# Computing K and V from one pass over the transposed activations, in blocks of 2048 rows

## The diff under test

The passes for K and V are merged. Each block is loaded once, in 2048 rows: the short slot is one half, the long slot two. Each step has eight matmuls, K and V in turn for each 512 rows, into PSUM columns 0 to 2047 (K) and 2048 to 4095 (V). The load buffers shrink from 4096 to 2048 columns. Two further lines change: a constant `KVDEPTH` that nothing reads, and a tuple in attention that is written in another way with the same value.

```diff
-        xnt = [EB2(nc.sbuf_tensor(f"xntB{i}", [128, SLOT_E[1]], BF16)) for i in range(2)]
+        xnt = [EB2(nc.sbuf_tensor(f"xntB{i}", [128, 2048], BF16)) for i in range(2)]
...
-            for which, (wofs, dst) in enumerate(((0, kt_s[s]), (128, vt_tmp[s]))):
-                first_mm = True
+            for half in range(e_s // 2048):
+                r0h = row0 + 2048 * half
                 for j in range(32):
                     pb = j % 2
-                    dl = P.emit(("sync", "scalar")[pb], lambda e, jj=j, p_=pb, r0=row0, es=e_s: e.dma_start_transpose(
-                        xnt[p_][:, 0:es], xnh[r0:r0 + es, 128 * jj:128 * (jj + 1)]),
+                    dl = P.emit(("sync", "scalar")[pb], lambda e, jj=j, p_=pb, r0=r0h: e.dma_start_transpose(
+                        xnt[p_][:, 0:2048], xnh[r0:r0 + 2048, 128 * jj:128 * (jj + 1)]),
                         waits=[("v", vcast), ("t", mm_done)], incs=[(f"bX{pb}", 16)])
-                    for ch in range(e_s // 512):
-                        mm_done = P.emit("tensor", lambda e, jj=j, p_=pb, c_=ch, wo_=wofs: e.matmul(
+                    for ch in range(4):
+                        P.emit("tensor", lambda e, jj=j, p_=pb, c_=ch: e.matmul(
                             pbig[:, 512 * c_:512 * (c_ + 1)],
-                            wkv_bf[:, 256 * jj + wo_:256 * jj + wo_ + 128],
+                            wkv_bf[:, 256 * jj:256 * jj + 128],
                             xnt[p_][:, 512 * c_:512 * (c_ + 1)],
                             start=(jj == 0), stop=(jj == 31)),
                             waits=[P.dw(f"bX{pb}")], incs=[("t", 1)])
+                        mm_done = P.emit("tensor", lambda e, jj=j, p_=pb, c_=ch: e.matmul(
+                            pbig[:, 2048 + 512 * c_:2048 + 512 * (c_ + 1)],
+                            wkv_bf[:, 256 * jj + 128:256 * jj + 256],
+                            xnt[p_][:, 512 * c_:512 * (c_ + 1)],
+                            start=(jj == 0), stop=(jj == 31)),
+                            incs=[("t", 1)])
...
-                            pp_free[ppi_p] = [("t", av), ("v", ac)]
+                            pp_free[ppi_p] = [("t", av), last_ac[i_p]]
```

More of the change, by code:

```diff
@@ L27 @@
 WCOEF = 36.0
+KVDEPTH = 4
 QSCALE = 128.0 ** -0.5
@@ L381, in build_nc @@
                             waits=[P.dw(f"bX{pb}")], incs=[("t", 1)])
+                        mm_done = P.emit("tensor", lambda e, jj=j, p_=pb, c_=ch: e.matmul(
[4 more added lines that the diff above has]
+                            incs=[("t", 1)])
                 wv = ws = 0
-                for ch in range(e_s // 512):
+                for ch in range(4):
                     if ch % 2 == 0:
-                        wv = P.emit("vector", lambda e, c_=ch, d_=dst: e.tensor_copy(
-                            out=d_[:, 512 * c_:512 * (c_ + 1)],
+                        wv = P.emit("vector", lambda e, c_=ch, s_=s, hf=half: e.tensor_copy(
+                            out=kt_s[s_][:, 2048 * hf + 512 * c_:2048 * hf + 512 * (c_ + 1)],
                             in_=pbig[:, 512 * c_:512 * (c_ + 1)]),
                             waits=[("t", mm_done)], incs=[("v", 1)])
-                    else:
-                        ws = P.emit("scalar", lambda e, c_=ch, d_=dst: e.copy(
-                            d_[:, 512 * c_:512 * (c_ + 1)],
+                        wv = P.emit("vector", lambda e, c_=ch, s_=s, hf=half: e.tensor_copy(
+                            out=vt_tmp[s_][:, 2048 * hf + 512 * c_:2048 * hf + 512 * (c_ + 1)],
+                            in_=pbig[:, 2048 + 512 * c_:2048 + 512 * (c_ + 1)]),
+                            waits=[("t", mm_done)], incs=[("v", 1)])
+                    else:
+                        ws = P.emit("scalar", lambda e, c_=ch, s_=s, hf=half: e.copy(
+                            kt_s[s_][:, 2048 * hf + 512 * c_:2048 * hf + 512 * (c_ + 1)],
                             pbig[:, 512 * c_:512 * (c_ + 1)]),
+                            waits=[("t", mm_done)], incs=[("s", 1)])
+                        ws = P.emit("scalar", lambda e, c_=ch, s_=s, hf=half: e.copy(
+                            vt_tmp[s_][:, 2048 * hf + 512 * c_:2048 * hf + 512 * (c_ + 1)],
+                            pbig[:, 2048 + 512 * c_:2048 + 512 * (c_ + 1)]),
                             waits=[("t", mm_done)], incs=[("s", 1)])
```

## The computation

```python
xn = _layernorm(x, axis=-1)                       # x: (4, 4096, 4096)
q = (xn @ Wq).reshape(b, s, 32, 128)
kv = xn @ Wkv                                     # Wkv: (4096, 256)
k, v = (kv[..., :128], kv[..., 128:])
scores = einsum('bqhd,bkd->bhqk', q, k) * 128 ** -0.5 + slopes * (kpos - qpos)
attn = softmax(where(causal, scores, -inf))
s = einsum('bhqk,bkd->bqhd', attn, v).reshape(b, s, h) @ Wo
w = qweight * scales + scaled_zeros
g = silu(einsum('bsi,oi->bso', xn, w) + bias)
x = x + s * g
```

## Where the time went without the edit

| what | value |
|---|---|
| time, median of 2 runs | 8225.15 us (8174.34 to 8275.95) |
| profiled execution, its own time | 8208.59 us |
| its span, slowest core (core 7) | 8207.0 us |
| other cores' spans | 8158.4 to 8191.1 us |
| TensorE matmul, busy | 4498.3 us (55%) |
| VectorE, busy | 2495.7 us (30%) |
| ScalarE, busy | 1802.7 us (22%) |
| chain that ended last: DMA into xntB | 8% of the span |
| chain that ended last: matmuls of line 376 | 4% of the span |

### One profiled run, no edit

How to read it: one execution, slowest core, us unless ns; L and a number is a source line. 1 busy time by engine, 2 the same in 40 slices (tenths; PEclk the granted TensorE clock), 3 DMA queues, 4 the chain that set the end, 5 groups by cost and what they waited for, 6 DMA issues and landing times.

```text
span 8207.0 us, 55954 instructions; the slowest of 8 cores (8158.4 to 8207.0 us)
## 1 busy us (share of the span) xinstructions
PE 4498.3 (55%) x18152; PEld 1783.8 (22%) x18152; DVE 2495.7 (30%) x3355; ACT 1802.7 (22%) x2712; POOL 0.2 (0%) x4
## 2 busy tenths in 40 slices
PE   0001333327776982201666689699666678968940
PEld 0000001103332432200111234244221123433410
DVE  4442000001110014423878800000588893000012
ACT  6773000000000004400443500000255372000000
POOL 0000000000000000000000000000000000000000
PEclk9999985558877995555777799899777789989975
DMA  7775344467766437897000033544100002344468
GB/s 275 295 293 189 84 95 107 107 128 158 154 152 122 96 99 215 213 296 256 1 26 1 1 88 85 103 105 102 37 1 26 1 1 61 85 102 103 101 166 285
DMA packets 1750960, 987.33 MB, mean 120 GB/s; under 512 B 1529234, under 2 KB 1684882, under 8 KB 1717650
## 3 DMA queue, kind: packets, MB, share of 16 engines
q1 hardware_dynamic: 1242770, 648.17, 31.7%
q10 hardware_dynamic: 507904, 335.58, 14.0%
HBM read 581.01 MB, written 251.66 MB: 101 GB/s over the span
## 4 chain that ended last, share of the span: by engine, by line
PE 46%; DMA 24%; DVE 14%; ACT 8%; issue 5%; SPq 2%; DVEq 0%; ACTq 0%
PE pbE L800 11%; PE pbE L752 11%; PE pqC L456 9%; DMA xntB<-xnh 8%; DVE rd_f L715 5%; PE pbigB L376 4%; DMA wqrC<-wq 4%; DMA wobh<-wobD 3%; DMA xA<-xkv 3%; DMA xcF<-xq 3%; ACT wfoD L520 2%; DVE accA L649 2%; PE pbE L639 2%; PE pbE L669 2%; ACT ppb L694 2%
## 5 line engine op out<-in xcount | busy, mean ns | idle before, releaser
L456 PE MATMUL pqC<-xntqC,wqbC 128*128 128x512 bf16 x4096 | 961.0, 400 | 315.5 <-DVE wqbC L437 259.1
L376 PE MATMUL pbigB<-xntB,wkv_bf 128*128 128x512 bf16 x768 | 344.9, 620 | 1413.9 <-DMA xntB<-xnh 1413.9
L800 PE MATMUL pbE<-attnTE,wftslE 128*128 128x512 bf16 x4096 | 901.7, 381 | 215.0 <-DMA wftslE<-wfth 119.0
L752 PE MATMUL pbE<-attnTE,woslE 128*128 128x512 bf16 x4096 | 898.9, 380 | 99.0 <-DVE stslE L757 79.6
L649 DVE TENSOR_TENSOR accA<-accA,ppb 128x512 f32<-128x512 f32 x1400 | 868.7, 686 | 65.3 <-ACT ppb L694 33.1
L694 ACT ACTIVATE ppb<-pbE,bslE 128x512 bf16<-128x512 f32 x1264 | 762.5, 712 | 572.6 <-PE pbE L669 563.7
L669 PE MATMUL pbE<-qtsE,kt 128*128 128x512 bf16 x1528 | 583.6, 439 | 379.9 <-DMA tsbE<-tstk 379.9
L456 PEld LDWEIGHTS pqC<-xntqC,wqbC 128*128 128x128 bf16 x4096 | 415.5, 102 | 861.4 <-issue 459.6
L639 PE MATMUL pbE<-ppb,vt 128*128 128x512 bf16 x1528 | 560.6, 405 | 73.3 <-ACT ppb L694 23.1
L800 PEld LDWEIGHTS pbE<-attnTE,wftslE 128*128 128x128 bf16 x4096 | 397.9, 98 | 718.8 <-issue 254.8
L752 PEld LDWEIGHTS pbE<-attnTE,woslE 128*128 128x128 bf16 x4096 | 397.3, 98 | 600.7 <-issue 135.1
(11 more groups left out here) (47 smaller groups left out, 2499.9 us busy)
## 6 DMA issues: line engine op xcount, KB each, us to landing
xA<-xkv SPq DMA_DIRECT2D x48, 2048.0 KB, 10.7
xnh<-xnA ACTq DMA_DIRECT2D x64, 1024.0 KB, 10.9
wqrC<-wq SPq DMA_DIRECT2D x32, 2048.0 KB, 18.6
qwD<-qw SPq DMA_DIRECT2D x32, 2048.0 KB, 9.2
worD<-wo SPq DMA_DIRECT2D x32, 2048.0 KB, 15.8
woslE<-wobh SPq DMA_DIRECT2D x64, 1024.0 KB, 9.1
wftslE<-wfth SPq DMA_DIRECT2D x64, 1024.0 KB, 8.6
xA<-xq SPq DMA_DIRECT2D x16, 2048.0 KB, 11.3
```

The source lines that it names most:

```text
L376: mm_done = P.emit("tensor", lambda e, jj=j, p_=pb, c_=ch, wo_=wofs: e.matmul(pbig[:, 512 * c_:512 * (c_ + 1)], wkv_bf[:, 256 * jj + wo_:2 ...
L456: mm_done = P.emit("tensor", lambda e, jj=j, c_=ch, p_=pb: e.matmul(pq[:, 2048 * p_ + 512 * c_:2048 * p_ + 512 * (c_ + 1)], wqb[p_][:, 128 ...
L752: mmw = P.emit("tensor", lambda e, h_=ht, qq=q_, p_=pbu: e.matmul(pb_[qq][:], wosl[p_][:, 128 * h_:128 * (h_ + 1)], attnT[qq][:, 512 * h_: ...
L800: mmf = P.emit("tensor", lambda e, g_=gg, qq=q_, p_=pbu, b_=buf, c_=coff: e.matmul(pb_[2 + qq][:], wftsl[p_][:, 128 * g_:128 * (g_ + 1)], ...
```

## Timing with the edit

The kernel now needs 3.2% less time.

The changed kernel took 0.9679 of the time of the kernel before (95% interval 0.9608 to 0.9749). That is a saving of 264 us (207 to 322). The plain medians, 8111.96 us of 11 executions against 8256.26 us of 10, include executions in which the cores of one die or both ran at a lower clock; the ratio leaves these out. The profiled execution took 7917.2 us against 8208.59 us.

A forecast was written before the change was run, and what follows sets the result against it. The K/V projection was taken as bound by a serial load-then-matmul loop: 1011 us before, 96 steps of 4.03 + 0.14 + 3.6 + 0.07 = 7.85 us (754 us) after, saving about 257 us; predicted 7950 us, range 7830 to 8020 us.

The forecast's parts named there:

- the new step: K/V projection after the change: 2048-row load 4.03, gap 0.14, eight matmuls 3.6, queue 0.07, together 7.85 us; 96 make 754 us.
- The old stage: K/V projection before the change: 64 short-slot steps of 6.1 us and 64 long-slot steps of 9.7 us, 1011 us.
- the saving of 257 us: K/V projection: 1011 us of serial steps before less 754 us after, all of it on the path.
- the 1030 us between the two edges of its windows: K/V projection before the change: profiled time from start of first window to end of last, set against the computed 1011 us.
- The branch in which the matmuls would double their speed: K/V projection: denser matmul bursts might run at the higher clock level, saving up to another 150 us; not expected.
- The strongest way to the other side: K/V projection: shorter loads as slow as 7.36 us would make 96 x 11.2 = 1075 us, kernel about 8270 us.
- the one of 7.36 us: K/V projection before the change: the slow load at the start of the long slot, 7.36 us.
- The evictions: K/V projection: claimed to stay the same in number and size; no time was given.

## Afterwards

### Why the prediction was right

**The main cause.** The K/V stage is a serial loop, in which a transposing load waits for the last matmul of the step before and the matmuls wait for the load. Its time is the number of steps times the sum of load, gap and matmuls. The change cuts 64 steps of 2048 rows and 64 of 4096 rows to 96 steps of 2048 rows, with the same 768 matmuls. The stage went from 1026.6 to 754.4 us on core 7, 272.2 us of that core's 295.2 us, and gave 262 to 272 us on every core. The saving of the whole kernel by the measured ratio is 264 us.

**The sum.** The prediction priced the new step at 4.03 + 0.14 + 3.6 + 0.07 = 7.85 us and 96 of them at 754 us; 754.4 us was measured on core 7. The old stage was priced at 1011 us by the loads of one short and one long step, and took 1012 to 1020 us on seven cores. On core 7 it took 1026.6 us: there the long slot's loads took 5.9 us in the median but up to 8.0 us. So the saving of 257 us was 15 us too small on this core and 5 us on core 1 (1018.3 to 756.0 us). The predicted 7950 us stands against 7961 us by the measured ratio. It does not follow from the 257 us, with which 8225 us would become 7968 us. It would follow from the 1030 us between the two edges of its windows (8225 - 1030 + 754 = 7949). The mechanism does not hang on these 18 us.

**Round trips, not bytes.** The stage's bytes were halved too, and the prediction didn't separate the two. With K and V in two passes again but blocks of 2048 rows, the bytes are those of before and the stage took 1193.3 us. With one pass and blocks of 1024 rows, the bytes are those of the changed kernel and the stage took 1010.7 us. The number of steps times the length of one gives 1188 and 1000 us. This also splits the gain on core 7: smaller blocks cost 167 us (175 to 182 us on the other cores), reading once for K and V gives back 439 us.

**The fixed part of a load.** Loads of 1024, 2048 and 4096 rows land in 3.1, 4.1 and 5.9 us in the median. Each 1024 rows add about 0.9 us, so some 2.2 us would be left with no rows at all (an estimate from the three). Half the load size is far from half the load time. The Trainium skill, page "DMA: Bandwidth & Descriptors", section "Latency and other measured facts", speaks of a fixed cost of about 2 us for each DMA, most of it the round trip that confirms the write; the 2.2 us agree with the size, and no run here shows its parts.

**The clock.** The prediction said that matmuls would stay 0.43 us apart, and they did, at the lower of TensorE's two levels (1.2 GHz): groups of 3.6 us of matmuls stand between loads of some 4.1 us. Its ground was the kernel before, where the spacing was 0.43 us at a granted clock of 1.00 as well as at 0.58 (it wrote 0.60); that it would hold for the new rhythm was a guess, and the range covered the other case. The branch in which the matmuls would double their speed, for which the range reached down to 7830 us, didn't occur here. It did with loads issued a step earlier, where TensorE sat idle for about 1.4 to 1.7 us between groups: matmuls 0.22 us apart in most groups, the stage's granted clock 0.92. A group of eight then took 1.9 us instead of 3.58 us, so 96 of them would have saved some 160 us (an estimate), close to the 150 us that the prediction put on it.

**The strongest way to the other side.** That the shorter loads would land as slowly as the one of 7.36 us didn't happen: the slowest of the 96 on any core took 5.1 us, the median 4.0 to 4.1 us. The evictions cost the same (12 copies on each of two engines), and the unused constant and the rewritten tuple leave no trace in the attention stage (4057.7 and 4054.5 us on core 7).

**What it named and did not price.** The prediction says that a load waits for the latest matmul whichever buffer it fills, and goes on. In this stage that wait costs more than the change saves, and the change kept it. With each load waiting only for the matmuls that had read its own buffer, and all loads on one queue, the stage took 366.2 us on core 1 against 756.0 us. With the one queue alone it took 758.0 us, so the difference comes from the earlier issue, together with the faster matmuls that came with it. How much of this the whole kernel keeps isn't shown: at the lowest it took 7752.05 us, where 7540 us was expected.

### What to carry to other kernels

Two buffers don't make a double-buffered loop: look in the chain of waits whether load and compute stand one after the other, and at which instruction the load's wait names. Where they are in series, count steps and price each one as load plus compute; bytes alone mislead, since a load has a fixed part. Then a change that merges two passes is worth the load trips that it removes, and a smaller block that it needs must be charged against it.

### What the runs showed of the hardware that was not expected

- The granted clock in the windows can read 1.00 while matmuls of 512 columns start 0.43 us apart: so in both kernels with groups of four matmuls (1193.3 and 1010.7 us for the stage). With groups of eight it reads 0.61 or 0.62, and the spacing is the same. In the normalization stage it reads 1.00 with no matmul at all, and in the residual stage 0.50 with none. Only the spacing tells the level there. The prediction had seen this in the short slot of the kernel before.
- Two transposing loads in flight on one queue lengthen each other only from 4.1 to 4.8 us in the median (4.6 to 5.1 us over the cores, 7.7 us at the longest), and the stage moves 138 GB/s instead of 67.
- Whether transposing loads alternate between two queues or use one made hardly a difference while they were in series: 756.0 and 758.0 us on core 1, and 2 to 12 us more over the eight cores.
